# A transformer block with 4-bit feed-forwards on one core: scales of the hidden blocks from GpSimd to VectorE, joint deviations in attention, and an earlier first gate

## The chip, the core and the metric

The kernel runs on one core of one Trainium2 chip, in 32-bit floats. The metric is the device time in microseconds (us). The kernel before takes 273.27 us in the median of three runs (272.75 to 273.39). The engines are named as in the profile: PE (TensorE), DVE (VectorE), ACT (ScalarE), POOL (GpSimd), SP (SyncE). L942 is line 942 of the kernel.

## What is computed

The input is 8 sequences of 512 rows and 128 columns. Three layers are added to it in turn:

```
x = x + 0.5 * ffn(layernorm(x))
x = x + attention(layernorm(x))        # causal, one head, 128 columns
x = x + 0.5 * ffn(layernorm(x))

ffn(x):  h = silu(linear(x, w_gate)) * linear(x, w_up);  return linear(h, w_down)     # 128 -> 352 -> 128
linear(x, w):  both operands first go through a blockwise 4-bit round trip:
    scale = max(max(abs(block of 16)) / 6, 1e-12)
    q = nearest of 0, 0.5, 1, 1.5, 2, 3, 4, 6 to abs(block / scale), times sign, times scale
```

## The kernel before, in words

The whole of x stays on chip in `resid`. Each sequence is four tiles of 128 rows. Every engine has its own program, and engines wait for each other by counting semaphores; within an engine the order is the order in which the program issues instructions. That order is written out by hand in `run_layers`, which every engine walks with its own step functions: `first` (first feed-forward), `attend` (attention) and `last` (last feed-forward). A step has parts 0 to 3 and works on several sequences at different depth.

**Feed-forward.** A sequence is two pairs of tiles (pairs 0 to 15 in the first layer, 16 to 31 in the last). For a pair n: PE multiplies gate into `b_g` and up into `b_u`; ACT takes the silu of `b_g` (`sg`, L693); DVE multiplies it with `b_u` (`hid`, L938); DVE takes the maximum of each block of 16 (`h_amax`, L942); the maxima are multiplied by a constant and bounded from below (`h_down_scale`: 128 x 44 values); DVE takes the reciprocal (`h_inv`, L960) and ACT a rescaled copy (`h_nscale`, L666); POOL multiplies the hidden values by the reciprocals (`h_v`, L506); ACT squares (`b_s`, L703); DVE adds and subtracts a rounding number (`h_sum`, L981, `h_ngrid`, L989); POOL multiplies by the scale (`hq`, L525); PE transposes into `b_g`, ACT copies (`hqT`), and PE multiplies down into `b_d`.

In the first feed-forward `h_down_scale` is made by POOL (`h_down` of its program, L501) for all 16 pairs, and in the last by DVE (L952).

The input rows go through a similar chain: moments and mean_variance on DVE, four small POOL instructions (`inv_std`, L458 to L465, the third a power), `x_normalise` on ACT (`xn`, four instructions), x_largest, x_down and x_inverse on DVE (`x_amax`, `x_down_scale`, `x_inv`), x_quotient on POOL (`x_v`), a square and a rounding number on ACT (`x_magic`), x_add_magic on POOL (`x_sum`, L487), x_take_magic on DVE (`x_ngrid`, L965), x_rescale on POOL (`late_xq`).

**Attention.** `attend` step k handles scores, softmax and mixing of sequence k, four row tiles i = 0 to 3. For the sequences behind it, it also normalises the rows of sequence k + 2 for attention (`att_norm`; `an_scaled` and `an` on POOL) and takes the rows of sequence k - 2 through the chain for the last feed-forward (`ffn_norm`). Of these, 6 of 8 sequences are normalised there (`AHEAD = 6`) and 6 are scaled there (`SCALED = 6`); the others are normalised and scaled in steps of the last feed-forward (`LATE_NORMALISED`, `LATE_SCALED`). In `LATE_SCALED` the entry 1: 5 has no effect before, as sequence 5 is scaled in attention.

**The seam.** After the last sequence's scores, ACT loads the silu table, DVE scales x of sequence 5, the last mixing is added to `resid`, and only then is the first gate written to `b_g`, whose banks the mixing uses.

What the diff touches stands below.

Of the kernel before, what the change touches and what calls it, by code (L numbers as in the profile page):

```python
# [27 lines left out]
def macaron_kernel(nc, x, W_q, W_k, W_v, w_gate, w_up, w_down, out):  # L28
# [20 lines left out]
    with ExitStack() as ctx:  # L49
# [15 lines left out]
        minus_half = sb("minus_half", [P, T])  # L65
        minus_one = sb("minus_one", [P, T])
        eps = sb("eps", [P, T])
# [104 lines left out]
        s_hdown = sem("h_down_scale_by_gpsimd")  # L172
# [39 lines left out]

        class LayerNorm:


            def __init__(self, name):
                self.stats = sb(f"{name}_stats", [P, T, 6])
                self.mean_var = sb(f"{name}_mean_var", [P, T, 2])
                self.nmean = sb(f"{name}_nmean", [P, T])
                self.var_eps = sb(f"{name}_var_eps", [P, T])  # L220
                self.rstd = sb(f"{name}_rstd", [P, T])
                self.nmean_rstd = sb(f"{name}_nmean_rstd", [P, T])
# [6 lines left out]
        def h_largest_done(n):  # L229
            return n + 1 if n < PAIRS * B else 2 * n + 1 - PAIRS * B  # L230

        def wait_h_down(eng, n):
            if n < PAIRS * B:
                eng.wait_ge(s_hdown, n + 1)
            else:
                eng.wait_ge(s_hmath, 2 * n + 2 - PAIRS * B)

        ffn_norm = LayerNorm("ffn_norm")
        att_norm = LayerNorm("att_norm")
# [33 lines left out]
        def run_layers(eng, first, first_rows, attend, last, last_rows, weights):  # L273
# [139 lines left out]
        def _(pool):  # L413
# [39 lines left out]
            def inv_std(norm, n, start):  # L453
# [4 lines left out]
                g.tensor_tensor(norm.var_eps[:, :], norm.mean_var[:, :, 1], eps[:, :], ALU.add).then_inc(norm.s_var, 1)  # L458
                g.tensor_tensor(norm.nmean[:, :], norm.mean_var[:, :, 0], minus_one[:, :], ALU.mult).then_inc(norm.s_var, 1)
                pool.wait_ge(norm.s_var, 2 * n + 1)  # L460
                g.tensor_tensor(norm.rstd[:, :], norm.var_eps[:, :], minus_half[:, :],
                                ALU.pow).then_inc(norm.s_rstd, 1)
                pool.wait_ge(norm.s_var, 2 * n + 2)
                pool.wait_ge(norm.s_rstd, 2 * n + 1)
                g.tensor_tensor(norm.nmean_rstd[:, :], norm.nmean[:, :], norm.rstd[:, :],  # L465
                                ALU.mult).then_inc(norm.s_rstd, 1)

            def an_normalise(b):
                pool.wait_ge(att_norm.s_rstd, 2 * b + 2)
                g.tensor_tensor(an_scaled[:, :, :], tiles(b), att_norm.rstd[:, :].unsqueeze(2).to_broadcast([P, T, D]),  # L470
# [3 lines left out]
                                att_norm.nmean_rstd[:, :].unsqueeze(2).to_broadcast([P, T, D]),  # L474
# [60 lines left out]
            def ffn(base):  # L535
                def step(b, k, new_rows=True, parts=(0, 1, 2, 3)):
# [4 lines left out]
                    if 0 in parts:  # L541
# [5 lines left out]
                        if start and pair(2 * k - 1):  # L547
                            h_down(2 * g - 1, 1, k == 1)
# [14 lines left out]
                    if 2 in parts:  # L563
                        if start and seq(k):
                            h_down(2 * g, 0, k == 0)
# [11 lines left out]
            def att_step(b, k, parts=range(T)):  # L577
                if ahead(k - 2) and 0 in parts:
                    inv_std(ffn_norm, B + b - 2, False)
                if ahead(k - 4) and 1 in parts:  # L580
                    x_add_magic(B + b - 4)
                if seq(k + 2) and 1 in parts:
                    inv_std(att_norm, b + 2, k == -2)
# [4 lines left out]
                if ahead(k - 3) and 3 in parts:  # L588
# [24 lines left out]
        def _(act):  # L613
            s = nc.scalar

            def load_table(function):

                s.activation(function_of_constant[:, :], minus_half[:, :], function).then_inc(s_table, 1)
# [27 lines left out]
            def x_normalise(n, b, par, some=range(T)):  # L646
                act.wait_ge(ffn_norm.s_rstd, 2 * n + 2)
# [13 lines left out]
            def h_scales(n, j, start):  # L661
                wait_h_down(act, n)
# [26 lines left out]
            def silu(n, j, start):  # L689
# [3 lines left out]
                s.activation(sg[:, j, :, :], b_g[:, :, 0:F], ACT.Silu).then_inc(s_silu, 1)  # L693

            def h_square(n, j, bank):
# [3 lines left out]
                elif bank == "scores":  # L699
                    act.wait_ge(s_nmax, 4 * B)  # L700
# [104 lines left out]
            def att_step(b, k, parts=range(T)):  # L805
                for i in parts:
# [31 lines left out]
                    if i == 1 and ahead(k - 2):  # L838
# [24 lines left out]
        def _(dve):  # L863
# [38 lines left out]
            def moments(norm, n, b, start):  # L902

                if not start:
                    dve.wait_ge(norm.s_rstd, 2 * n)
# [40 lines left out]
            def h_down(n, j, start):  # L946
                dve.wait_ge(s_hmath, h_largest_done(n))
# [8 lines left out]
            def h_inverse(n, j, start):  # L956
                wait_h_down(dve, n)
# [62 lines left out]
            def first_ffn_step(b, k, new_rows=True, parts=(0, 1, 2, 3)):  # L1020
                g = b
                x1, x2 = rows_to_scale(0, b, k, new_rows), rows_to_normalise(0, b, k, new_rows)
                if 0 in parts:
# [466 lines left out]
```

## Time and profile before

| what | value |
|---|---|
| median of the runs | 273.27 us |
| time of the profiled execution | 273.19 us |
| its span | 271.4 us |
| PE busy | 238.0 us (88%), 1419 instructions |
| DVE busy | 222.3 us (82%), 593 |
| POOL busy | 208.6 us (77%), 290 |
| ACT busy | 177.0 us (65%), 382 |
| clock of TensorE, mean over the span | 0.987 of full |

The span is the profiled part of the execution; 1.79 us of the time lie around it. Busy shares are averages over stages that differ: start (to 34 us), first feed-forward (to 113 us), attention (to 178 us), last feed-forward (to the end). They say which engines are full somewhere, not which one a stage waits for.

### The profile page before, as it was taken

Reading aid. Unit: us, or ns where it says so; the run is one execution under the profiler, and the core shown is the slowest. Engines: PE = TensorE matmul, PEld = TensorE weight load, DVE = VectorE, ACT = ScalarE, POOL = GpSimd, SP = SyncE. Lnnn points to the kernel's source line nnn. Section 1 sums busy time; section 2 is a strip of 40 time slices with the busy share of each in tenths; the row PEclk is TensorE's granted clock in tenths of the full one; section 3 lists DMA queues with packets and bytes.
Section 4 is the critical chain, followed back from the end, with each engine's and each line's share of the span. In section 5 each row is a group of like instructions: output and inputs, shape, how many; then the busy total and the mean of one; then the engine's idle time right before and its main releaser. Section 6 shows DMA issues by size and latency. Waiting matters only on the chain.

```text
span 271.4 us, 4966 instructions
## 1 busy us (share of the span) xinstructions
PE 238.0 (88%) x1419; PEld 183.6 (68%) x1419; DVE 222.3 (82%) x593; ACT 177.0 (65%) x382; POOL 208.6 (77%) x290
## 2 busy tenths in 40 slices
PE   0492879999999799999999999969789899899995
PEld 0471557787787677887788766845458568668685
DVE  3776999999999766627789997877999898987883
ACT  2545576786786464865679887983757758756562
POOL 4666689999999988635667899727788898896681
PEclk9999599999999999999999999999999999999999
DMA  7800000000000000000000000000000010110104
GB/s 174 243 0 1 0 2 2 0 2 1 0 2 1 0 4 0 0 4 0 0 4 1 0 2 0 5 1 0 0 0 18 24 39 10 32 39 2 39 0 117
DMA packets 7424, 5.24 MB, mean 19 GB/s; under 512 B 294, under 2 KB 6630, under 8 KB 7398
## 3 DMA queue, kind: packets, MB, share of 16 engines
q1 hardware_dynamic: 6822, 4.56, 6.1%
q10 hardware_dynamic: 576, 0.38, 0.6%
q8 instruction: 11, 0.18, 0.3%
q14 instruction: 15, 0.12, 0.1%
HBM read 2.83 MB, written 2.10 MB: 18 GB/s over the span
## 4 chain that ended last, share of the span: by engine, by line
PE 38%; POOL 18%; DVE 17%; issue 15%; ACT 9%; DMA 1%; DVEq 0%; POOLq 0%; ACTq 0%
PE b_d L1330 7%; POOL hq L525 6%; PE b_s L1373 5%; PE b_g L1281 4%; PE b_u L1291 4%; POOL h_v L506 3%; PE b_g L1305 3%; PE b_g L1400 3%; DVE hid L938 2%; ACT xn L649 2%; PE b_u L1387 2%; PE b_x L1438 2%; DVE h_amax L942 2%; POOL resid L533 2%; PE b_g L1242 2%
## 5 line engine op out<-in xcount | busy, mean ns | idle before, releaser
L506 POOL TENSOR_TENSOR h_v<-hid,h_inv 128x704 f32<-128x704 f32 x31 | 43.0, 1387 | 11.3 <-DVE h_inv L960 10.5
L1330 PE MATMUL b_d<-wdT,hqT 128*128 128x128 f32 x372 | 50.3, 277 | 0.5 <-ACT hqT L717 0.5
L1281 PE MATMUL b_g<-wguT,xqT 128*128 128x352 f32 x128 | 45.9, 481 | 5.4 <-ACT hqT L717 2.6
L525 POOL TENSOR_TENSOR hq<-h_ngrid,h_nscale 128x352 f32<-128x352 f32 x63 | 48.2, 786 | 2.4 <-DVE h_ngrid L989 1.9
L1330 PEld LDWEIGHTS b_d<-wdT,hqT 128*128 128x128 f32 x372 | 45.9, 191 | 2.9 <-ACT resid L722 0.7
L1291 PE MATMUL b_u<-wguT,xqT 128*128 128x352 f32 x128 | 44.0, 466 | 0.5 <-DVE hid L938 0.5
L717 ACT ACTIVATE hqT<-b_g 128x384 f32<-128x384 f32 x64 | 27.8, 485 | 10.9 <-PE b_g L1305 10.9
L938 DVE TENSOR_TENSOR hid<-sg,b_u 128x704 f32<-128x704 f32 x32 | 28.1, 877 | 6.9 <-PE b_u L1291 5.1
L693 ACT ACTIVATE sg<-b_g 128x704 f32<-128x704 f32 x32 | 24.0, 749 | 14.6 <-PE b_g L1281 14.4
L1281 PEld LDWEIGHTS b_g<-wguT,xqT 128*128 128x128 f32 x128 | 22.4, 194 | 16.3 <-ACT hqT L717 4.1
L1291 PEld LDWEIGHTS b_u<-wguT,xqT 128*128 128x128 f32 x128 | 23.4, 193 | 13.8 <-DVE hid L938 2.9
L1305 PEld LDWEIGHTS b_g<-ident,hq 128*128 128x128 f32 x192 | 21.6, 141 | 15.5 <-ACT sg L693 8.4
L981 DVE SCALAR_TENSOR_TENSOR h_sum<-b_s,h_v 128x704 f32<-128x704 f32 x31 | 26.9, 867 | 5.9 <-ACT b_s L703 5.9
L1305 PE MATMUL b_g<-ident,hq 128*128 128x128 f32 x192 | 27.9, 278 | 4.3 <-ACT sg L693 2.3
L649 ACT ACTIVATE xn<-resid,ffn_norm_nmean_rstd,ffn_norm_rstd 128x128 f32<-128x128 f32 x64 | 26.8, 484 | 5.9 <-POOL ffn_norm_nmean_rstd L465 5.9
L942 DVE TENSOR_REDUCE h_amax<-hid 128x44 f32<-128x704 f32 x32 | 28.2, 880 | 0.6
L989 DVE SCALAR_TENSOR_TENSOR h_ngrid<-b_s,h_sum 128x704 f32<-128x704 f32 x31 | 27.2, 878 | 0.3
L703 ACT ACTIVATE b_s<-h_v 128x704 f32<-128x704 f32 x31 | 23.6, 762 | 4.7 <-POOL h_v L506 4.6
L666 ACT ACTIVATE h_nscale<-h_down_scale 128x44 f32<-128x44 f32 x32 | 7.5, 236 | 24.3 <-POOL h_down_scale L501 13.2
L1373 PE MATMUL b_s<-anT,aqT 128*128 128x128 f32 (+3 forms) x64 | 21.2, 434 | 0.0
L1167 DVE CUSTOM_DVE_ANT_0 masked<-b_s,above 128x128 f32<-128x128 f32 (+3 forms) x32 | 15.3, 477 | 6.4 <-PE b_s L1373 3.6
L813 ACT ACTIVATE probs<-masked,nmax 128x128 f32<-128x128 f32 (+3 forms) x32 | 17.8, 557 | 3.5 <-DVE nmax L1167 3.2
(125 smaller groups left out, 483.5 us busy)
## 6 DMA issues: line engine op xcount, KB each, us to landing
out<-resid SPq DMA_DIRECT2D x7, 256.0 KB, 2.3
resid<-L_attn_x SPq DMA_DIRECT2D x2, 256.0 KB, 4.8
w_gate_raw<-L_ffn_w_gate SPq DMA_DIRECT2D x1, 176.0 KB
w_up_raw<-L_ffn_w_up SPq DMA_DIRECT2D x1, 176.0 KB
w_down_raw<-L_ffn_w_down ACTq DMA_DIRECT2D x1, 176.0 KB, 5.3
out<-resid SPq DMA_DIRECT2D x1, 128.0 KB, 1.8
out<-resid SPq DMA_DIRECT2D x2, 64.0 KB, 1.6
qkv_raw<-L_attn_W_q ACTq DMA_DIRECT2D x1, 64.0 KB, 2.8
```

Source lines behind the costliest of these rows:

```text
L506: g.tensor_tensor(h_v4[:, j, :].rearrange("p (n k) -> p n k", k=BLOCK), hid[:, j, :, :].rearrange("p t (n k) -> p (t n) k", k=BLOCK), h_in ...
L525: g.tensor_tensor(hq[:, j, t, 0:F].rearrange("p (n k) -> p n k", k=BLOCK), h_ngrid[:, j, t * F:(t + 1) * F].rearrange("p (n k) -> p n k", ...
L649: last = s.activation(xn[:, par, t, :], resid[:, bass.ds(b * T + t, 1), :], ACT.Identity, bias=ffn_norm.nmean_rstd[:, t:t + 1], scale=ffn_ ...
L717: s.activation(hqT[:, n % 2, t, :], b_g[:, t, 0:FC * P], ACT.Copy).then_inc(s_hqT, 1)
L938: v.tensor_tensor(hid[:, j, :, :], sg[:, j, :, :], b_u[:, :, 0:F], ALU.mult).then_inc(s_h, 1)
L942: v.tensor_reduce(h_amax[:, j, :, 0:4], hid[:, j, :, :].rearrange("p t f -> p (t f)").rearrange("p (a c k) -> p a c k", c=4, k=BLOCK), AX. ...
L989: v.scalar_tensor_tensor(halves(h_ngrid, j), b_s[:, :, 0:F], ROUND_BASE, halves(h_sum, j), ALU.add, ALU.subtract).then_inc(s_hgrid, 1)
L1281: last = t_.matmul(b_g[:, t, 0:F], xqT[:, par, c * P:(c + 1) * P], wguT[:, 0, :], start=True, stop=True)
L1291: last = t_.matmul(b_u[:, t, 0:F], xqT[:, par, c * P:(c + 1) * P], wguT[:, 1, :], start=True, stop=True)
L1305: last = t_.transpose(b_g[:, t, c * P:(c + 1) * P], hq[:, j, t, c * P:(c + 1) * P], ident[:, :])
L1330: last = t_.matmul(at, hqT[0:r, j, t, c * P:(c + 1) * P], wdT[0:r, c, :], start=not start and not before_last and c == 0, stop=(c == FC - 1))
L1373: t_.matmul(b_s[:, i % 2, 0:w], aqT[:, par, i * P:(i + 1) * P], anT[:, par, 0:w], start=True, stop=True).then_inc(s_sc, 1)
```

## The change

- **Scales.** `h_down` of POOL is removed; DVE makes `h_down_scale` for every pair. In the first feed-forward its 16 instructions stand on DVE after x_inverse (odd pairs) and after x_take_square (even pairs). ACT and DVE now wait for `s_hmath` alone.
- **Joint deviations.** In attention steps 2 to 5 the two calls of `inv_std` (for `att_norm` and `ffn_norm`) become one, `both_inv_std`, over tensors of twice the columns. It waits for both mean_variance. `x_normalise` of tiles 0 and 1 moves from i = 1 to i = 2 on ACT.
- **Scaled in attention: 5** instead of 6. Sequence 5 is scaled in step 1 of the last feed-forward.
- **First gate.** The gate of pair 16 is written to `b_s` after the last maximum of the scores, ahead of `attend(B, B, ...)`; its silu reads `b_s`, and h_square waits for that silu. The parts of `last` step 0 are interleaved with those of `attend(B, B)`.

```diff
-    SCALED = 6
+    SCALED = 5
+    JOINT = 4
...
             weights("table for feed-forward")
-            attend(B, B, (0, 1, 2))
+            weights("first gate of feed-forward")
             last(0, 0, False, (0,))
+            attend(B, B, (0,))
+            attend(B, B, (1,))
+            attend(B, B, (2,))
+            last(0, 0, False, (1,))
+            last(0, 0, False, (2,))
             attend(B, B, (3,))
-            last(0, 0, False, (1, 2, 3))
+            last(0, 0, False, (3,))
             steps(last, 1, B + 1)
+
+        def gate_bank(n):
+            return b_s if n == PAIRS * B else b_g
...
+            def both_inv_std(q):
+
+                for norm in (att_norm, ffn_norm):
+                    pool.wait_ge(norm.s_mean_var, norm.first_joint + q + 1)
+                    pool.wait_ge(norm.s_rows, norm.first_joint + q)
+                g.tensor_tensor(both_var_eps[:, :, :], both_mean_var[:, :, :, 1],
+                                eps[:, :].rearrange("p (w t) -> p w t", w=2), ALU.add).then_inc(s_both_var, 1)
...
+                g.tensor_tensor(both_rstd[:, :, :], both_var_eps[:, :, :],
+                                minus_half[:, :].rearrange("p (w t) -> p w t", w=2), ALU.pow).then_inc(s_both_rstd, 1)
...
-            def h_down(n, j, start):
-                pool.wait_ge(s_hmath, n + 1)
-                if not start:
-                    pool.wait_ge(s_hns, n - 1)
-                g.tensor_scalar(h_down_scale[:, j, :].rearrange("p (a c) -> p a c", c=4), h_amax[:, j, :, 0:4],
-                                TIE_DOWN / 6.0, LEAST_SCALE, ALU.mult, ALU.max).then_inc(s_hdown, 1)
...
             def att_step(b, k, parts=range(T)):
-                if ahead(k - 2) and 0 in parts:
+                joint = seq(k - 2) and att_norm.joint(b + 2)
+                if ahead(k - 2) and 0 in parts and not joint:
                     inv_std(ffn_norm, B + b - 2, False)
+                if joint and 1 in parts:
+                    both_inv_std(b - 2)
+                elif seq(k + 2) and 1 in parts:
+                    inv_std(att_norm, b + 2, k == -2)
...
-                    if i == 1 and ahead(k - 2):
+                    if i == 2 and ahead(k - 2):
                         act.wait_ge(s_xv, B + b - 3)
                         x_normalise(B + b - 2, b - 2, k % 2, (0, 1))
...
                     if x1:
                         x_inverse(x1[0])
+                    if pair(2 * k - 1):
+                        h_down(2 * g - 1, 1, k == 1)
...
                     if x1:
                         x_take_square(x1[0])
+                    if seq(k):
+                        h_down(2 * g, 0, k == 0)
...
-                    if i == 1 and ahead(k - 3):
+                    if i == 1 and 0 <= k - 3 < SCALED:
                         x_largest(B + b - 3, (k - 3) % 2)
...
+                elif piece == "first gate of feed-forward":
+                    gate(PAIRS * B, 0, B, 0, "scores")
```

## Rows read from the trace of the kernel before

**Rows 1.** Windows, core 0: start:end, us, busy time of each engine (instructions), clock.

```profile
55.20:86.70 31.50, 31.11 (x194) 24.81 (x193) 30.98 (x70) 24.18 (x55) 30.09 (x43) 1.00 0.01 2
```

**Rows 2.** Timeline of POOL, first feed-forward: start, duration, engine, line, operation, output<-inputs.

```profile
72.97 0.36 POOL L501 TENSOR_SCALAR h_down_scale<-h_amax 128x44 f32<-128x44 f32 x1
73.40 1.06 POOL L479 TENSOR_TENSOR x_v<-xn,x_inv 128x512 f32<-128x512 f32 x1
```

**Rows 3.** Timeline of DVE, ACT and PE, one period; in brackets idle before, and releaser.

```profile
59.52 0.89 DVE L938 TENSOR_TENSOR hid<-sg,b_u 128x704 f32<-128x704 f32 x1
...
62.90 0.24 ACT L666 ACTIVATE h_nscale<-h_down_scale 128x44 f32<-128x44 f32 x1 [1.11 <-POOL h_down_scale L501]
...
68.53 1.35 PE L1291 MATMUL b_u<-wguT,xqT 128*128 128x352 f32 x4
...
69.44 0.42 DVE L960 RECIPROCAL h_inv<-h_down_scale 128x44 f32<-128x44 f32 x1
...
69.98 0.89 DVE L938 TENSOR_TENSOR hid<-sg,b_u 128x704 f32<-128x704 f32 x1
```

**Rows 4.** Timeline of DVE and POOL, last feed-forward, around DVE's scale.

```profile
198.78 0.20 DVE L952 TENSOR_SCALAR h_down_scale<-h_amax 128x44 f32<-128x44 f32 x1
...
199.02 0.43 DVE L960 RECIPROCAL h_inv<-h_down_scale 128x44 f32<-128x44 f32 x1
...
199.38 0.89 DVE L981 SCALAR_TENSOR_TENSOR h_sum<-b_s,h_v 128x704 f32<-128x704 f32 x1
...
203.96 1.53 POOL L525 TENSOR_TENSOR hq<-h_ngrid,h_nscale 128x352 f32<-128x352 f32 x2
...
204.66 0.19 DVE L952 TENSOR_SCALAR h_down_scale<-h_amax 128x44 f32<-128x44 f32 x1
204.78 0.89 DVE L989 SCALAR_TENSOR_TENSOR h_ngrid<-b_s,h_sum 128x704 f32<-128x704 f32 x1
```

**Rows 5.** Timeline of POOL and DVE, end of the first feed-forward.

```profile
91.72 0.36 POOL L501 TENSOR_SCALAR h_down_scale<-h_amax 128x44 f32<-128x44 f32 x1
...
97.04 1.39 POOL L506 TENSOR_TENSOR h_v<-hid,h_inv 128x704 f32<-128x704 f32 x1 [0.55 <-DVE h_inv L960]
...
104.00 0.36 POOL L501 TENSOR_SCALAR h_down_scale<-h_amax 128x44 f32<-128x44 f32 x1
...
104.40 0.43 DVE L960 RECIPROCAL h_inv<-h_down_scale 128x44 f32<-128x44 f32 x1 [1.50 <-POOL h_down_scale L501]
...
104.91 1.39 POOL L506 TENSOR_TENSOR h_v<-hid,h_inv 128x704 f32<-128x704 f32 x1 [0.55 <-PE b_g L1305]
```

**Rows 6.** Timeline of DVE and POOL, attention steps 5 and 6.

```profile
154.16 0.29 DVE L1167 CUSTOM_DVE_ANT_0 masked<-b_s,above 128x128 f32<-128x128 f32 x1
...
157.35 0.20 POOL L458 TENSOR_TENSOR ffn_norm_var_eps<-ffn_norm_mean_var,eps 128x4 f32<-128x4 f32 x1
...
157.65 1.02 POOL L461 TENSOR_TENSOR ffn_norm_rstd<-ffn_norm_var_eps,minus_half 128x4 f32<-128x4 f32 x1
...
162.54 0.29 DVE L1167 CUSTOM_DVE_ANT_0 masked<-b_s,above 128x128 f32<-128x128 f32 x1
...
165.76 0.29 DVE L1134 COPY probsT<-b_u 128x128 f32<-128x128 f32 x1 [1.42 <-PE b_u L1387]
...
166.25 0.20 POOL L458 TENSOR_TENSOR ffn_norm_var_eps<-ffn_norm_mean_var,eps 128x4 f32<-128x4 f32 x1
...
171.75 0.29 DVE L1167 CUSTOM_DVE_ANT_0 masked<-b_s,above 128x128 f32<-128x128 f32 x1
```

**Rows 7.** Timeline of DVE and PE, seam to the last feed-forward.

```profile
181.57 0.19 DVE L925 TENSOR_SCALAR x_down_scale<-x_amax 128x33 f32<-128x33 f32 x1 [0.86 <-ACT x_nscale L658]
...
183.46 0.86 PE L1281 MATMUL b_g<-wguT,xqT 128*128 128x352 f32 x2 [1.53 <-DVE resid L1147]
...
185.61 0.89 DVE L938 TENSOR_TENSOR hid<-sg,b_u 128x704 f32<-128x704 f32 x1 [0.81 <-PE b_u L1291]
...
192.20 0.88 DVE L938 TENSOR_TENSOR hid<-sg,b_u 128x704 f32<-128x704 f32 x1
```

More of the change, by code:

```diff
@@ L211, in w_rows, with __init__ @@
             return WR if m < 2 else P
+        both_mean_var = sb("both_mean_var", [P, 2, T, 2])
+        both_nmean = sb("both_nmean", [P, 2, T])
+        both_var_eps = sb("both_var_eps", [P, 2, T])
+        both_rstd = sb("both_rstd", [P, 2, T])
+        both_nmean_rstd = sb("both_nmean_rstd", [P, 2, T])
+        s_both_var = sem("both_var_ready")
+        s_both_rstd = sem("both_rstd_math")
         class LayerNorm:
-            def __init__(self, name):
+            def __init__(self, name, which, first_joint):
                 self.stats = sb(f"{name}_stats", [P, T, 6])
[L218 to L222, printed above, removed]
+                self.mean_var = both_mean_var[:, which, :, :]
+                self.nmean = both_nmean[:, which, :]
+                self.var_eps = both_var_eps[:, which, :]
+                self.rstd = both_rstd[:, which, :]
+                self.nmean_rstd = both_nmean_rstd[:, which, :]
+                self.first_joint = first_joint
                 self.s_stats = sem(f"{name}_stats_done")
@@ L227, in __init__, with joint, alone, wait_rstd @@
                 self.s_rows = sem(f"{name}_rows_ready")
[L229 to L239, printed above, removed]
+            def joint(self, n):
+                return self.first_joint <= n < self.first_joint + JOINT
+            def alone(self, n):
+                return n if n < self.first_joint else n - JOINT
+            def wait_rstd(self, eng, n):
+                if self.joint(n):
+                    eng.wait_ge(s_both_rstd, 2 * (n - self.first_joint) + 2)
+                else:
+                    eng.wait_ge(self.s_rstd, 2 * self.alone(n) + 2)
+        ffn_norm = LayerNorm("ffn_norm", 1, B)
+        att_norm = LayerNorm("att_norm", 0, 4)
         block = ctx.enter_context(nc.Block())
@@ L457, in inv_std @@
                     pool.wait_ge(norm.s_rows, n)
[L458 to L461, printed above, removed]
+                g.tensor_tensor(norm.var_eps, norm.mean_var[:, :, 1], eps[:, 0:T], ALU.add).then_inc(norm.s_var, 1)
@@ L587, in att_step @@
                     an_normalise(b + 2)
-                if ahead(k - 3) and 3 in parts:
+                if 0 <= k - 3 < SCALED and 3 in parts:
                     pool.wait_ge(s_xsum, B + b - 3)
@@ L692, in silu @@
                     act.wait_ge(s_h, n - 1)
-                s.activation(sg[:, j, :, :], b_g[:, :, 0:F], ACT.Silu).then_inc(s_silu, 1)
+                s.activation(sg[:, j, :, :], gate_bank(n)[:, :, 0:F], ACT.Silu).then_inc(s_silu, 1)
             def h_square(n, j, bank):
@@ L1280, in gate @@
                     c = 2 * j + t
-                    last = t_.matmul(b_g[:, t, 0:F], xqT[:, par, c * P:(c + 1) * P], wguT[:, 0, :], start=True, stop=True)
+                    last = t_.matmul(gate_bank(n)[:, t, 0:F], xqT[:, par, c * P:(c + 1) * P], wguT[:, 0, :], start=True, stop=True)
                 last.then_inc(s_gate, 1)
@@ L1338, in step @@
                     start = base == 0
-                    first_bank = "weights" if start else "attention"
+                    first_bank = "weights" if start else "scores"
                     if 0 in parts:
-                        if seq(k):
+                        if seq(k) and (start or k > 0):
                             gate(2 * g, 0, g, k % 2, first_bank if k == 0 else "silu" if k == 1 else "copied")
@@ L1350, in step @@
                         if seq(k):
-                            gate(2 * g + 1, 1, g, k % 2, "silu" if k < 2 else "copied")
+                            gate(2 * g + 1, 1, g, k % 2,
+                                 "attention" if k == 0 and not start else "silu" if k < 2 else "copied")
                         if not start and k == B - 1:
```

53 lines of the change are left out of this document (29 added, 24 removed).

## The prediction

> **What bounds the kernel now.** I read the page's busy line first, then the windows by stage, then the waits, and then the timeline of each engine in the stages. No engine bounds the whole span, so each stage is read by itself.
>
> In the steady part of the first feed-forward (55.2 to 86.7 us, three sequences) three engines are full at once: PE 31.11, DVE 30.98 and POOL 30.09 of 31.5 us [rows 1]. The period, from one `hid` of an odd pair to the next, is 69.98 - 59.52 = 10.46 us [rows 3]. POOL shows no idle there: `x_v` starts 0.43 us after `h_down_scale`, as fast as POOL can follow [rows 2], so its loop is the tightest. ACT waits 1.11 us for POOL's `h_down_scale` at 62.90, where VectorE's h_amax had ended long before. DVE is close behind POOL: only before `hid` at 69.98 has it slack, held by an `up` matmul that ends at 68.53 + 1.35 = 69.88. The reciprocal at 69.44 is followed 0.54 us later [rows 3]; elsewhere one is followed after 199.38 - 199.02 = 0.36 [rows 4]. The slack is thus 0.18 us a period. Once POOL is relieved, DVE sets the pace.
>
> Between 84.9 and 104.9 us, where the first feed-forward runs out and POOL also normalises rows for attention, the numbers differ: DVE waits (1.50 us at 104.40, for POOL's `h_down_scale`, which started at 104.00 behind the attention rows), then POOL waits 0.55 us for DVE's reciprocal. The same ping-pong is at 97.04 [rows 5]. POOL is the bound and the scale's way over it is pure delay.
>
> In attention a step takes DVE 162.54 - 154.16 = 8.38 us at step 5 with almost no gap, and 171.75 - 162.54 = 9.21 in step 6, 1.42 us of it a wait for PE at 165.76. PE had waited for POOL's `an`. POOL's loop over the same work is 166.25 - 157.35 = 8.90 us [rows 6].
>
> At the seam to the last feed-forward, DVE's x_down waits 0.86 us (ACT is loading a table), the mixing into `resid` comes behind it, the gate waits 1.53 us for `resid`, and `hid` of pair 16 starts at 185.61 [rows 7].
>
> **The change, part by part.**
>
> *Scaling of the maxima to DVE, 16 pairs.* POOL loses 16 instructions that hold it for 0.43 us each [rows 2], 6.9 us in all. DVE gains 16. Its price is between two rows of the same instruction in the last feed-forward: 204.78 - 204.66 = 0.12 us when the next instruction does not need it, 199.02 - 198.78 = 0.24 when it does [rows 4]. In the new order an h_add_magic or h_take_magic usually stands between it and the reciprocal, so I take 0.12. A span of POOL is 0.36 where the spacing is 0.43; I use spacings. The Trainium skill (Perfetto Trace Analysis, "GPSIMD Engine Instruction") also says to time GPSIMD by start-to-start spacing and not by span; by spans POOL's relief would be 5.8 us, and neither figure enters the sum directly.
>
> Up to 86.7 us: 12 pairs x 0.12 = 1.4 us more on DVE, less five periods x 0.18 of slack (0.9), and the start-up waits (DVE waits for x work there) take some more. DVE's period becomes 10.46 - 0.18 + 0.24 = 10.52. Net +0.2 us; ends: -1.0 (the order settles on PE, which is free of the 0.3 us it now waits per period) and +2.0 (each costs 0.24). POOL's own loop falls to 10.46 - 0.86 = 9.6 and is covered.
>
> 84.9 to 104.9 us: three scales leave POOL's chain (91.72, one at 96.13, 104.00; [rows 5] has first and last): 3 x 0.43 = 1.29, and the two waits of 0.55 go with them: 2.39 us. The other engines must follow. POOL's attention rows end where the scale starts now, 104.00; two scales and one wait earlier (0.86 + 0.55) that is 102.6. DVE's reciprocal at 104.40 loses its wait of 1.50 and stands at 102.9; the work ahead of it comes earlier by the two scales that POOL no longer does (0.86), and its own scale (0.12) and duration (0.43) are added: ready at 102.6. So h_v of pair 14 starts at about 102.6 instead of 104.91, 2.3 us earlier. For pair 15 DVE's chain max, scale, sum, reciprocal is what is late next, and gives back about 0.1. I take -2.3; ends -1.0 (only the 0.86 of the first two scales reaches PE, and PE is what then ends last) and -2.8.
>
> *Joint deviations, attention steps 2 to 5.* Two groups of four POOL instructions become one on twice the columns. A group costs 0.20 + 0.20 + 1.02 + 0.20 = 1.62 us (the power is 1.02, the addition 0.20 [rows 6]). No row has a power of 8 columns: it is between 1.02 (all fixed) and 2.04 (all per column). POOL's loop goes from 8.90 to 7.3, or to 8.3 at the dear end: both under DVE's 8.38, so the price hardly matters. The joint group starts only when both mean_variance are there, and stands ahead of x_add_magic, so `an` comes 0.6 to 1.6 us earlier than now and the wait of PE for it goes. DVE's waits on the deviations then lie behind an earlier event. Steps 2 and 3 are paced by PE and win nothing. In step 6 the copy at 165.76 starts as early as PE can serve it: PE's own work is late next, and leaves about 0.7 of the 1.42; the x_ngrid that ran into a POOL instruction gains some too. I take -1.15; ends -0.4 and -1.9. The first half of x_normalise moves from piece 1 to piece 2 on ACT: no instruction more; it stands where ACT now waits for the maximum of piece 3, and it lets the exponential of piece 2 go first. Nothing, ends -0.3 and +0.3.
>
> *Sixth block scaled in the feed-forward, first gate early.* The max, scale and reciprocal of x block 13 leave the seam: the 0.86 wait goes and the mixing starts as soon as PE has it. The gate of pair 16 goes to `b_s` (free after the last maximum) before the last probability transposes. It holds PE some 1.2 us, half in an idle spot, and pushes those transposes 0.4. Now the gate's second half, the silu and `up` lie behind the addition into `resid`: 185.61 - 183.46 = 2.15 us. Then the gate and silu are before it and `up` beside it, so `hid` can follow the addition at once; the addition itself gains the 0.86 and loses the 0.4 of the pushed transposes. That is 2.6, less 0.1 for the silu's place behind the table load: `hid` of pair 16 starts 2.5 us earlier, at 183.1 [rows 7]. The three x instructions come back in step 1 of the feed-forward, where DVE is busy: 1.1 us, and about 0.3 more because DVE's x_ngrid then meets POOL's h_v. At `hid` of pair 18 (192.20 now [rows 7]) 1.1 us are left, and ACT, POOL and PE there are equally early. I take -1.1; ends -0.3 and -2.0. The last feed-forward is unchanged and shifts as a whole.
>
> **Sum**, against the profiled execution (span 271.4, its time 273.19, which is 0.08 under the median of the runs, 273.27): 0.2 - 2.3 - 1.15 - 1.1 = -4.35, so 268.8 us.
>
> **Rivals.**
>
> 1. *DVE is the dearer place*: each scale costs 0.24 on the DVE-bound part of the first feed-forward. 12 x 0.24 - 0.9 = 2.0 instead of 0.2: 270.6 us. For it: DVE is already within 0.18 of the period [rows 3]. Against: the spacing of 0.12 [rows 4].
>
> 2. *The shared port* (slower). If the scale on DVE can't run beside a POOL instruction, it waits for the end of one that runs: POOL is busy 30.09 of 31.5 us [rows 1], its instructions there last 1.1 to 1.5, so 0.6 on average, 11 times before the stage is left: +6.6, 275.4 us. It decides from 4.35 / 11 = 0.4 us per scale. Against: at 204.66 a scale took 0.19 us in the middle of POOL's hq that ran from 203.96 for 1.53 us [rows 4]. The Trainium skill (SBUF — State Buffer, "Who interferes with whom") says that a VectorE `tensor_scalar` can enter a two-port mode, and that it and a GpSimd instruction then block each other fully; by that rule this rival would be the forecast, and the trace does not agree with it here.
>
> 3. *Attention keeps its pace*: DVE, not POOL, sets steps 4 to 6, and the wait of 1.42 is refilled by PE. The third term is 0: 270.0 us. For it: 8.38 with hardly a gap.
>
> 4. *PE sets the first feed-forward once POOL is free*: the ACT chain (1.11 us wait) releases the silu and so a PE stall of about 0.3 each period; if DVE hides its additions, five periods give 1.5 more: 267.1 us. Against: DVE's sum of 10.52.
>
> 5. *The gains don't add*: what the first seam gives is waited for at the start of attention (a table load, PE's backlog of down matmuls), and the second seam takes back its gain with the moved x work. Then some 0.7 us are left: 272.5 us.
>
> **How the numbers follow.** The forecast has 0.60; rival 1 0.13, rival 3 0.09, rival 4 0.06, rival 5 0.06, rival 2 0.06. Faster by over 0.3% (0.8 us, about what this measurement can tell from no change) is the forecast with 1, 3 and 4: 0.88; within 0.3% 0.06; slower 0.06. The forecast's own range is 267.3 to 270.2; the range that takes in rivals 1, 3 and part of 4 is 267.0 to 270.9.
>
> **What would show it.** Right: the period of `hid` in the first feed-forward between 10.4 and 10.6 with POOL now idle near 0.9 us of it, and DVE's scale followed within 0.13 us; h_v of pair 14 at about 102.6; no wait of DVE for a POOL scale; the first masked of attention 2.3 us earlier; step 6 of attention near 8 us; `hid` of 16 to `hid` of 18 longer than now by about 1.4 us. Wrong: a period of 10.8 or more, a scale on DVE that lasts 0.5 us or more, a seam that is no shorter.

## The result and the profile after

The changed kernel takes 269.39 us in the median of six runs (268.17 to 269.57), the kernel before 272.92 (six runs, 272.64 to 273.39): ratio 0.986, 95% interval 0.984 to 0.9881. The forecast was 268.8 us. The profiled execution took 269.29 us with a span of 267.5, against 273.19 and 271.4, so both differ by 3.9 us. The medians differ by 3.5. The granted clock is 0.987 of full in both.

The busy line of the page of the changed kernel:

```profile
PE 237.2 (89%) x1419; PEld 183.4 (69%) x1419; DVE 224.4 (84%) x609; ACT 179.3 (67%) x382; POOL 199.2 (74%) x258
```

POOL lost 32 instructions and 9.4 us, DVE gained 16 and 2.1 us. To see where the time went, the two traces are cut at the same landmarks on DVE: the start of `hid` of a pair, and the start of the 128 x 128 `masked` that opens attention step k. A negative difference is time won.

| stretch | before | after | difference | forecast |
|---|---|---|---|---|
| start to `hid` 0 | 19.90 | 19.92 | +0.02 | 0 |
| `hid` 0 to `hid` 12 | 66.82 | 66.57 | -0.25 | +0.2 |
| `hid` 12 to `masked` 0 | 26.69 | 24.47 | -2.22 | -2.3 |
| `masked` 0 to `masked` 7 | 58.34 | 58.24 | -0.10 | -1.15 |
| `masked` 7 to `hid` 18 | 20.45 | 18.95 | -1.50 | -1.1 |
| `hid` 18 to `hid` 31 | 65.06 | 65.45 | +0.39 | 0 |
| `hid` 31 to the last write of `resid` | 11.83 | 11.57 | -0.26 | 0 |

The sum is -3.9. One gain of the forecast is missing nearly whole: that in attention.

**First feed-forward.** The same window as [rows 1] (columns: start:end, us, busy time and instructions of PE, weight loads, DVE, ACT, POOL):

```profile
55.20:86.70 31.50, 31.31 (x195) 24.92 (x194) 31.36 (x77) 24.49 (x55) 28.53 (x37) 1.00 0.01 2
```

DVE is now busy for 31.36 of 31.50 us and POOL for 28.53. The timeline of one period, which answers [rows 3]:

```profile
59.38 0.83 DVE L967 TENSOR_TENSOR hid<-sg,b_u 128x704 f32<-128x704 f32 x1
...
61.73 0.35 DVE L960 RECIPROCAL x_inv<-x_down_scale 128x33 f32<-128x33 f32 x1
61.99 0.14 DVE L981 TENSOR_SCALAR h_down_scale<-h_amax 128x44 f32<-128x44 f32 x1
62.05 0.87 DVE L1010 SCALAR_TENSOR_TENSOR h_sum<-b_s,h_v 128x704 f32<-128x704 f32 x1
62.50 0.24 ACT L695 ACTIVATE h_nscale<-h_down_scale 128x44 f32<-128x44 f32 x1 [0.78 <-POOL hq L555]
62.84 0.42 DVE L989 RECIPROCAL h_inv<-h_down_scale 128x44 f32<-128x44 f32 x1
...
68.54 0.19 DVE L981 TENSOR_SCALAR h_down_scale<-h_amax 128x44 f32<-128x44 f32 x1
68.64 0.88 DVE L1018 SCALAR_TENSOR_TENSOR h_ngrid<-b_s,h_sum 128x704 f32<-128x704 f32 x1
69.44 0.42 DVE L989 RECIPROCAL h_inv<-h_down_scale 128x44 f32<-128x44 f32 x1
69.78 0.83 DVE L967 TENSOR_TENSOR hid<-sg,b_u 128x704 f32<-128x704 f32 x1
```

The second scale holds DVE for 68.64 - 68.54 = 0.10 us. The first is followed after 62.05 - 61.99 = 0.06 us, but this is not its whole price. In the kernel before, `h_sum` stood in its place behind the same reciprocal:

```profile
61.93 0.36 DVE L931 RECIPROCAL x_inv<-x_down_scale 128x33 f32<-128x33 f32 x1
62.20 0.83 DVE L981 SCALAR_TENSOR_TENSOR h_sum<-b_s,h_v 128x704 f32<-128x704 f32 x1
62.95 0.42 DVE L960 RECIPROCAL h_inv<-h_down_scale 128x44 f32<-128x44 f32 x1
```

There `h_sum` was followed after 62.95 - 62.20 = 0.75 us, and now after 62.84 - 62.05 = 0.79. From `x_inv` to `h_inv` it is 1.02 us before and 1.11 after: the first scale costs about 0.10 us too. The reciprocal at 69.44 is followed after 0.34 us instead of 0.54: the slack was used up. The slack was 0.20 a period and the two scales cost 0.20. The period is 69.78 - 59.38 = 10.40 us instead of 10.46; the last 0.06 are at the `hid` behind the reciprocal, whose span is 0.83 instead of 0.89.

**End of the first feed-forward.** POOL, answering [rows 5]:

```profile
102.26 1.39 POOL L536 TENSOR_TENSOR h_v<-hid,h_inv 128x704 f32<-128x704 f32 x1 [0.26 <-DVE h_inv L989]
...
106.28 1.39 POOL L536 TENSOR_TENSOR h_v<-hid,h_inv 128x704 f32<-128x704 f32 x1 [1.14 <-DVE h_inv L989]
```

`h_v` of pair 14 starts 2.65 us earlier than at 104.91. The next one waits for DVE, which is late now, as the forecast had it.

**Attention.** POOL and DVE in the changed kernel, steps 4 to 6:

```profile
143.34 0.29 DVE L1200 CUSTOM_DVE_ANT_0 masked<-b_s,above 128x128 f32<-128x128 f32 x1
...
146.99 1.65 POOL L498 TENSOR_TENSOR both_rstd<-both_var_eps,minus_half 128x8 f32<-128x8 f32 x1
...
150.19 1.04 POOL L507 TENSOR_TENSOR an_scaled<-resid,both_rstd 128x512 f32<-128x512 f32 x1
150.26 1.51 DVE L994 TENSOR_TENSOR x_ngrid<-x_magic,x_sum 128x512 f32<-128x512 f32 x1
151.30 1.37 POOL L510 TENSOR_TENSOR an<-an_scaled,both_nmean_rstd 128x512 f32<-128x512 f32 x1
...
152.59 0.29 DVE L1200 CUSTOM_DVE_ANT_0 masked<-b_s,above 128x128 f32<-128x128 f32 x1
...
161.63 0.29 DVE L1200 CUSTOM_DVE_ANT_0 masked<-b_s,above 128x128 f32<-128x128 f32 x1
...
163.21 0.29 DVE L1167 COPY probsT<-b_u 128x128 f32<-128x128 f32 x1
...
169.20 0.29 DVE L1200 CUSTOM_DVE_ANT_0 masked<-b_s,above 128x128 f32<-128x128 f32 x1
```

and the same two instructions in the kernel before, where DVE's went first:

```profile
152.66 0.69 DVE L965 TENSOR_TENSOR x_ngrid<-x_magic,x_sum 128x512 f32<-128x512 f32 x1
152.73 1.51 POOL L470 TENSOR_TENSOR an_scaled<-resid,att_norm_rstd 128x512 f32<-128x512 f32 x1
```

The steps 4, 5 and 6 took 8.33, 8.38 and 9.21 us before (25.92 in all) and take 9.25, 9.04 and 7.57 after (25.86). Step 6 won 1.64 us, more than forecast; steps 4 and 5 gave 1.58 of it back. In each of these two `x_ngrid` starts 0.07 us behind POOL's `an_scaled` and takes 1.51 us instead of 0.69. It ends 0.54 us after `an_scaled` does (151.77 against 151.23): it waited. POOL's `an`, issued behind it, then took 1.37 instead of 1.04. Before, DVE lost nothing here and POOL lost 0.47 in step 4, where POOL had room; in step 5 `an_scaled` started 1.09 us behind `x_ngrid` and neither lost anything. The `x_ngrid` of step 6 takes 1.25 us in both kernels, beside POOL's `x_v`.

Step 6 won because DVE no longer waits there: the copy that waited 1.42 us for PE [rows 6] stands at 163.21 with less than 0.1 us idle before it. Part of this is only that DVE comes there 1.58 us later, as the runs on attention below show.

**Seam.** DVE and ACT, answering [rows 7]:

```profile
178.47 0.74 ACT L722 ACTIVATE sg<-b_s 128x704 f32<-128x704 f32 x1
...
179.29 0.87 DVE L1180 SCALAR_TENSOR_TENSOR resid<-b_g,rinv,resid 128x128 f32<-128x128 f32 x3
...
180.33 0.88 DVE L967 TENSOR_TENSOR hid<-sg,b_u 128x704 f32<-128x704 f32 x1
...
188.15 0.88 DVE L967 TENSOR_TENSOR hid<-sg,b_u 128x704 f32<-128x704 f32 x1
```

and the same addition in the kernel before, whose `hid` stands at 185.61:

```profile
182.28 0.87 DVE L1147 SCALAR_TENSOR_TENSOR resid<-b_g,rinv,resid 128x128 f32<-128x128 f32 x3
```

The silu now ends at 179.21, before the addition into `resid`, and `hid` of pair 16 starts 180.33 - 179.29 = 1.04 us after the start of the addition instead of 185.61 - 182.28 = 3.33. That is 2.29 us won behind the addition, where 2.15 were forecast; the addition itself comes 0.44 us earlier from `masked` 7, where 0.86 less 0.4 were forecast. From `masked` 7 `hid` of pair 16 comes at 11.13 instead of 13.86 us (-2.73). `hid` of pair 18 is 7.82 us behind it, instead of 6.59: 1.23 are given back.

### The profile page after: what moved, and what is told of

Its sections match the earlier page's. It is cut to its first block, busy times and chain, and to the rows that moved or that the text cites. A ratio compares the mean times of both kernels' runs of the same rounds, so it can differ in the third digit from the quotient of the medians.

```text
span 267.5 us, 4946 instructions
## 1 busy us (share of the span) xinstructions
PE 237.2 (89%) x1419; PEld 183.4 (69%) x1419; DVE 224.4 (84%) x609; ACT 179.3 (67%) x382; POOL 199.2 (74%) x258
## 4 chain that ended last, share of the span: by engine, by line
PE 30%; DVE 27%; POOL 17%; issue 17%; ACT 7%; DMA 1%; DVEq 0%; POOLq 0%; ACTq 0%
DVE hid L967 5%; PE b_s L1411 5%; POOL hq L555 5%; PE b_d L1367 4%; POOL h_v L536 4%; DVE h_amax L971 4%; PE b_u L1425 2%; DVE h_ngrid L1018 2%; PE b_g L1438 2%; PE b_d L1438 2%; PE b_g L1318 2%; DVE ffn_norm_stats L936 2%; PE b_g L1342 2%; DVE x_amax L947 2%; POOL resid L563 2%
## 5 line engine op out<-in xcount | busy, mean ns | idle before, releaser
L1318 PE MATMUL b_g<-wguT,xqT 128*128 128x352 f32 x124 | 44.3, 480 | 4.6 <-ACT hqT L746 2.6
L1318 PEld LDWEIGHTS b_g<-wguT,xqT 128*128 128x128 f32 x124 | 21.8, 194 | 15.0 <-ACT hqT L746 4.1
L722 ACT ACTIVATE sg<-b_g 128x704 f32<-128x704 f32 x31 | 23.2, 750 | 12.2 <-PE b_g L1318 11.9
L678 ACT ACTIVATE xn<-resid,both_nmean_rstd,both_rstd 128x128 f32<-128x128 f32 x64 | 26.9, 484 | 6.0 <-POOL both_nmean_rstd L485 6.0
```

The lines of the kernel that those rows point to most:

```text
L1318: last = t_.matmul(gate_bank(n)[:, t, 0:F], xqT[:, par, c * P:(c + 1) * P], wguT[:, 0, :], start=True, stop=True)
```

## The experiments

The twelve kernels ran in three groups of four, each group on one chip beside the kernel before, whose medians were 272.74 (first group), 273.26 (second) and 272.79 (third). The start-up, up to the first `hid`, takes 19.2 to 20.3 us in the fourteen traces. So each trace is also compared from `hid` 0 to `hid` 31, which has less of this scatter: 237.36 us before, 233.68 after (-3.68).

### The parts, each alone

*scales_only*: the kernel before with the scales on DVE and nothing else.

```diff
+                    if pair(2 * k - 1):
+                        h_down(2 * g - 1, 1, k == 1)
...
+                    if seq(k):
+                        h_down(2 * g, 0, k == 0)
```

> The kernel before with only the scales of the hidden blocks moved to VectorE. Theory A (the gain is where the first feed-forward runs out, since POOL's queue there loses three scales and two hand-overs): first maximum of the scores 2.4 us earlier than 113.41, all of it after 86.7 us, period of hid in the first feed-forward 10.40, and nothing given back later: about 270.5 us against 272.9. Rival B (the gain needs the other parts, since the start of attention is paced by PE and its table load): under 1 us, 272 or more.

270.16 us (269.80 to 270.52), ratio 0.9896 (0.9866 to 0.9926). `hid` 0 to 31: 235.16, -2.20. Attention, 58.31 us, is as before. The first `masked` stands at 110.61. So this part is the larger half of the gain, and all of it falls ahead of attention: 2.44 us from `hid` 0 to `masked` 0, of which 0.26 are given back late in the last feed-forward.

*joint_only*: the kernel before with the joint deviations and the moved x_normalise.

```diff
+    JOINT = 4
...
-                    if i == 1 and ahead(k - 2):
+                    if i == 2 and ahead(k - 2):
```

> The kernel before with only the joint deviations and the later x_normalise. Theory A (POOL's time saved, about 1.0 us a step, is eaten because x_ngrid on DVE now meets an_scaled on POOL and waits for its end): within 0.5 us of before, x_ngrid of 1.5 us twice in attention. Rival C (DVE's own sum sets the steps, and nothing collides): x_ngrid stays at 0.69 and the three steps from 145.8 to 171.7 take the same 25.9 us or a little less.

271.93 us (271.64 to 273.55), ratio 0.998 (0.996 to 1.0): the interval reaches no change. `hid` 0 to 31 -0.11; steps 4 to 6 take 25.87 us. Its DVE timeline shows the same long instruction, so neither the scales nor the seam bring it:

```profile
153.16 1.04 POOL L512 TENSOR_TENSOR an_scaled<-resid,both_rstd 128x512 f32<-128x512 f32 x1
153.23 1.51 DVE L1010 TENSOR_TENSOR x_ngrid<-x_magic,x_sum 128x512 f32<-128x512 f32 x1
```

*seam_only*: the kernel before with the early gate and five sequences scaled in attention.

```diff
-    SCALED = 6
+    SCALED = 5
...
+            weights("first gate of feed-forward")
             last(0, 0, False, (0,))
```

> The kernel before with only five blocks scaled in attention and the first gate early. Theory A (the seam shortens by itself: hid of pair 16 is 2.7 us nearer to the last step of attention, of which 1.2 are given back in step 1 where x of block 5 is scaled): 1.4 to 1.5 us faster, about 271.5 us. Rival D (the seam's gain needs the joint deviations, since ACT reaches the table load late without the moved x_normalise): under 0.7 us.

272.02 us (271.38 to 272.75), ratio 0.9967 (0.9947 to 0.9987). `hid` 0 to 31 -0.98; `masked` 7 to `hid` 16 is 11.48 us (-2.38) and to `hid` 18 19.30 (-1.15). These 1.15, and the 0.7 of the medians, are less than the 1.4 to 1.5 us expected. Alone, the parts give -2.20 - 0.11 - 0.98 = -3.29 of the -3.68 that they give together: they add, with 0.4 us more when together, and rival 5 falls.

*undo_joint*: the changed kernel with the order and the separate deviations of before.

```diff
-    JOINT = 4
+    JOINT = 0
```

> The changed kernel with two separate groups of deviations again, in their old order, and x_normalise of tiles 0 and 1 back in piece 1. Theory A (joint deviations are worth nothing where they stand, for the collision they cause): the three steps of attention from the fifth first maximum to the eighth again 25.9 us, x_ngrid there 0.69, 0.69, 1.24; the seam 0.2 to 0.4 us longer; the kernel 0 to 0.4 us slower than the changed one. Rival (they carry part of the 3.9 us): 270.3 us or more.

268.83 us (268.68 to 269.25), ratio 0.985 (0.982 to 0.9881). Steps 4 to 6 take 25.92 us, and `x_ngrid` 0.69 with `an_scaled` at 1.51 behind it. `hid` 0 to 31 is 0.45 longer than after, and 0.34 of it are in the seam: 19.29 us from `masked` 7 to `hid` 18 against 18.95. With the collision, the joint deviations are worth 0.1 to 0.5 us by the traces. The medians do not show it: this kernel's is 0.56 below the changed kernel's, with a start-up 0.47 us shorter in the trace.

### What holds attention

*take_later*: the changed kernel with `x_ngrid` behind the moments on DVE, near the end of `an_scaled`.

```diff
-                    if i == 3 and ahead(k - 4):
-                        x_take_magic(B + b - 4)
                     if i == 3 and ahead(k - 1):
                         moments(ffn_norm, B + b - 1, b - 1, True)
+                    if i == 3 and ahead(k - 4):
+                        x_take_magic(B + b - 4)
```

> The changed kernel with x_take_magic behind the moments in piece 3 of an attention step on VectorE, so that it is issued 0.8 us later, when an_scaled on POOL is about to end. Theory A (the port costs DVE 0.8 us in each of steps 4 and 5): those two steps take 0.5 to 0.75 us less each, x_ngrid 0.7 to 0.9 us, the kernel 0.8 to 1.4 us faster than the changed one, 268.0 to 268.6 us. Rival C (the steps are set by DVE's sum or by PE's wait for the attention rows): unchanged, 269.4, or slower as POOL's second row instruction is pushed on.

267.53 us (267.24 to 268.58), ratio 0.9815 (0.9781 to 0.9849).

```profile
149.02 0.87 DVE L936 BATCH_NORM_STATS2 ffn_norm_stats<-resid 128x6 f32<-128x128 f32 x4
149.04 1.04 POOL L507 TENSOR_TENSOR an_scaled<-resid,both_rstd 128x512 f32<-128x512 f32 x1
149.80 0.82 DVE L994 TENSOR_TENSOR x_ngrid<-x_magic,x_sum 128x512 f32<-128x512 f32 x1
150.15 1.37 POOL L510 TENSOR_TENSOR an<-an_scaled,both_nmean_rstd 128x512 f32<-128x512 f32 x1
```

The moments, with one SBUF input, fill the time beside `an_scaled` at their usual 0.87 us, and `x_ngrid` takes 0.82. Over the three steps `x_ngrid` takes 0.82 + 0.82 + 0.68 us instead of 1.51 + 1.51 + 1.25, which is 1.95 less, and the steps take 8.35 + 8.16 + 7.82 = 24.33 us instead of 25.86. Steps 4 and 5 lose 0.90 and 0.88 us, more than the 0.5 to 0.75 expected, and step 6 takes 0.25 more. Of the 1.53 us, 0.64 are given back up to `hid` 16.

*changed_again* (the changed kernel itself, no edit) and *take_later_again* ran beside each other in the third group:

> The changed kernel itself, on the same chip as the three that follow, to compare them with. Expected as measured: 269.4 us, within 0.5, 1.2 to 1.6% under the kernel before; period of hid 10.40, two x_ngrid of 1.5 us in attention.

> take_later once more beside the changed kernel on one chip. Theory A (the collision of x_ngrid with an_scaled costs the changed kernel about 1.4 us between its first and last hid): 1.2 to 1.9 us faster than the changed kernel. Rival (the gain of 1.9 in the medians was mostly the chip's start): under 0.7.

269.58 us (268.44 to 269.64), ratio 0.9866 (0.9835 to 0.9897), and 268.77 us (267.91 to 268.88), ratio 0.984 (0.9812 to 0.9867). Their steps 4 to 6 are 25.84 and 24.36 us, and `hid` 0 to 31 233.73 and 232.88. So the swap is worth 0.85 us on the same chip by trace, 0.8 by the medians. This lies between the two expectations (1.2 to 1.9, and under 0.7); in the first group 0.5 us of its lead was gained ahead of `hid` 12. It is the fastest version of the study that computes the layers, below both kernels.

*later_no_joint*: undo_joint with the same swap.

> x_take_magic behind the moments, as in take_later, but with the two separate groups of deviations (old order and place of x_normalise). Theory A (joint deviations pay once the collision is gone): steps 4 to 6 of attention take 1.0 us or more longer than take_later's 24.3 us; the kernel 268.5 to 269.3 us. Rival (the later take alone makes the gain): within 0.4 us of take_later, 267.5.

269.16 us (269.11 to 270.49), ratio 0.9879 (0.9839 to 0.9919); steps 4 to 6 26.03 us, `hid` 0 to 31 234.31. Without the joint deviations the swap wins nothing. With it, they win 26.03 - 24.33 = 1.70 us of attention, 1.4 to 2.0 from `hid` 0 to 31 and 0.4 to 1.6 by the medians (against take_later_again and take_later, in other groups). Where they win it is shown by one instruction of step 6, first in later_no_joint:

```profile
162.86 0.29 DVE L1165 COPY probsT<-b_u 128x128 f32<-128x128 f32 x1 [1.97 <-PE b_u L1423]
```

and then in take_later:

```profile
161.19 0.29 DVE L1167 COPY probsT<-b_u 128x128 f32<-128x128 f32 x1 [0.99 <-PE b_u L1425]
```

Steps 4 and 5 take 8.40 and 8.16 us without the joint deviations, and 8.35 and 8.16 with them: nothing is won there, and DVE is idle for only 0.3 to 0.4 us of each. Step 6 takes 9.46 without and 7.82 with them, and 0.98 of the difference is DVE's wait for PE. So the forecast's gain exists, and lies in step 6, where it was placed; the collision in steps 4 and 5 hid it.

*one_input*: the changed kernel, where attention's `x_ngrid` reads `x_sum` alone and leaves out the subtraction of `x_magic`. It asks whether two SBUF inputs are what waits.

```diff
+                v.tensor_scalar(x_ngrid[:, :], x_sum[:, :], -1.0, ROUND_BASE, ALU.mult, ALU.add).then_inc(s_xgrid, 1)
```

> The changed kernel with x_ngrid in attention computed from x_sum alone (a constant in place of x_magic; the subtraction of the square is left out), so that VectorE reads one tensor of SBUF. Place and order are as in the changed kernel. Theory A (two inputs in SBUF make DVE and POOL exclude each other): the instruction no longer takes 1.5 us beside an_scaled but 0.7 or less, and POOL's an is back at 1.04; steps 4 and 5 shorten by 0.6 to 0.9 us each. Rival (any VectorE instruction of SBUF to SBUF waits there, or a wait of another kind is hidden in the 1.5): it stays at 1.2 to 1.5.

267.91 us (267.72 to 268.39), ratio 0.9823 (0.9791 to 0.9855).

```profile
149.49 1.04 POOL L507 TENSOR_TENSOR an_scaled<-resid,both_rstd 128x512 f32<-128x512 f32 x1
149.56 1.25 DVE L999 TENSOR_SCALAR x_ngrid<-x_sum 128x512 f32<-128x512 f32 x1
150.61 1.10 POOL L510 TENSOR_TENSOR an<-an_scaled,both_nmean_rstd 128x512 f32<-128x512 f32 x1
...
173.73 0.42 DVE L999 TENSOR_SCALAR x_ngrid<-x_sum 128x512 f32<-128x512 f32 x1
```

The theory that two inputs are what waits falls in its simple form: the instruction with one input still waits. It takes 0.42 us alone and 1.25 behind `an_scaled`. The wait, 0.83, is the same as that of the two-input form (1.51 - 0.69 = 0.82); only its own part is shorter. At 0.42 against 0.69 us for the same 512 columns it runs in a faster form. Steps 4 to 6 take 25.07 us. This kernel does not compute the layers' result, and only its times are used. The Trainium skill (SBUF — State Buffer, "Who interferes with whom") names both cases: a VectorE instruction with two SBUF inputs, or with one in a two-port mode, shares an exclusive lock with GpSimd's reads, and whichever is issued first keeps it to its end. The traces agree from both sides (before: POOL 1.51; after: DVE 1.51).

### DVE's scale itself

*scale_twice*: the changed kernel with a second, unused scale after each one of the first feed-forward.

```diff
+                if twice:
+                    v.tensor_scalar(spare[:, j, :].rearrange("p (a c) -> p a c", c=4), h_amax[:, j, :, 0:4],
+                                    TIE_DOWN / 6.0, LEAST_SCALE, ALU.mult, ALU.max)
```

> The changed kernel with each scale of the first feed-forward done twice on VectorE (the second into a spare tensor, 16 more instructions). Theory A (DVE sets the pace of the first feed-forward since POOL is free, and a scale costs the 0.12 us of its spacing): the period of hid grows from 10.40 to 10.63 us, the first maximum of the scores comes 1.3 to 1.6 us later. Rival (DVE has slack, PE sets the 10.40): the period stays within 0.05, later by under 0.5 us.

269.75 us (269.15 to 270.04), ratio 0.9878 (0.9845 to 0.9912).

```profile
59.52 0.83 DVE L968 TENSOR_TENSOR hid<-sg,b_u 128x704 f32<-128x704 f32 x1
...
68.80 0.18 DVE L982 TENSOR_SCALAR h_down_scale<-h_amax 128x44 f32<-128x44 f32 x1
68.90 0.19 DVE L986 TENSOR_SCALAR spare<-h_amax 128x44 f32<-128x44 f32 x1
...
70.14 0.82 DVE L968 TENSOR_TENSOR hid<-sg,b_u 128x704 f32<-128x704 f32 x1
```

The period is 10.62 us instead of 10.40: 0.11 for each scale more. DVE sets the pace, and the price was in the trace of before. From `hid` 0 to `masked` 0 the 16 additional ones cost 1.09 us, less than the 1.3 to 1.6 expected.

*flat_maxima*: the changed kernel with the gap between the groups of maxima taken out.

```diff
-        h_amax = sb("h_amax", [P, 2, 11, 5])
+        h_amax = sb("h_amax", [P, 2, 11, 4])
```

> The changed kernel with the block maxima stored without the gap in each group (pitch 4 in place of 5), so that the scale on VectorE reads and writes runs of 44 numbers. Theory of the port (an instruction of SBUF to SBUF over unbroken runs takes VectorE's fast form, as the 0.42 us of 512 columns in one_input shows, and that form and POOL exclude each other; the gap is what has kept the scale out of it): each scale waits for POOL's instruction, 0.3 to 1.2 us, the period of hid grows by 0.5 us or more and the kernel by 4 to 12 us. Rival (the length or the kind decides, 44 columns are too few): period 10.40, time unchanged.

271.36 us (270.98 to 271.66), ratio 0.9946 (0.9927 to 0.9965): more than half of the gain is gone (1.43 us of changed_again's 3.21 are left). The scale's line in the two traces, first of flat_maxima, then of the changed kernel (ns, shortest, median, longest):

```profile
L981 DVE TENSOR_SCALAR h_down_scale<-h_amax x32: 122/222/991, 22.6 to 257.2; 128x44 f32<-128x44 f32 x32
```

```profile
L981 DVE TENSOR_SCALAR h_down_scale<-h_amax x32: 140/188/201, 23.1 to 255.4; 128x44 f32<-128x44 f32 x32
```

and one of them, in flat_maxima:

```profile
61.05 1.53 POOL L555 TENSOR_TENSOR hq<-h_ngrid,h_nscale 128x352 f32<-128x352 f32 x2
...
62.15 0.47 DVE L981 TENSOR_SCALAR h_down_scale<-h_amax 128x44 f32<-128x44 f32 x1
62.54 0.88 DVE L1010 SCALAR_TENSOR_TENSOR h_sum<-b_s,h_v 128x704 f32<-128x704 f32 x1
```

This scale ends with POOL's hq, at 62.6. Without the gap it can be shorter than any of the changed kernel (0.12 against 0.14 us), but it waits for POOL, up to 0.99 us; the period is 10.72. The expectation of 4 to 12 us was too dear, since only the scales that start beside a POOL instruction wait, and not all of those. With a gap after each group of four it is never longer than 0.20 us. The 11 groups are an odd outermost dimension in the input, while the output is unbroken; the Trainium skill (VectorE: DVE Perf Modes, "Mode 2×_2P") asks for an even outermost dimension, or an odd one that is equal on both sides, for the mode that uses both ports. The two layouts agree with that.

*later_both*: take_later with the same order in the last feed-forward, where `x_ngrid` started behind POOL's `hq` three times and took 1.29, 1.03 and 1.03 us.

```diff
-                        elif x1:
-                            x_take_magic(base + x1[0])
                         if pair(2 * k - 1) and (start or k < B):
                             h_take_magic(2 * g - 1, 1, start and k == 1)
+                        if x1 and not start:
+                            x_take_magic(base + x1[0])
```

> take_later, and in the last feed-forward x_take_magic stands behind h_take_magic too (three places, where x_ngrid takes 1.28, 1.03 and 1.03 us beside POOL). Theory A (a later issue finds POOL's instruction over): x_ngrid 0.7 to 0.8 there and 0 to 0.9 us faster than take_later. Rival (POOL's x_rescale and h_v, which wait for x_ngrid there, come later by 0.8 and PE with them): 0.3 to 1.5 us slower.

269.07 us (268.51 to 269.58), ratio 0.9865 (0.9836 to 0.9894), `hid` 0 to 31 233.64. There `x_ngrid` falls to 0.68 us three times, and nothing is won: `hid` 0 to 31 is 0.8 us longer than in take_later_again, and the median 0.3. That the x work behind it comes later and costs more than the wait saved is the expectation's rival; no run shows which instruction pays.

## Why the prediction was right, and where it was not

**Scale on DVE, steady part: right in mechanism, a little dear.** +0.2 was forecast, -0.25 came. Each scale cost about 0.10 us of DVE where 0.12 was taken, and the slack was 0.20 a period where 0.18 was taken, so the slack covered both scales: 10.40 instead of 10.52. POOL is idle for (31.50 - 28.53) / 3 = 0.99 us a period, as expected (0.9). ACT's wait of 1.11 us for the scale is gone, and one of 0.78 for POOL's hq stands there. Rival 1 (0.24 each) and rival 4 (PE as the bound) fall by scale_twice.

**End of the first feed-forward: right.** -2.3 forecast, -2.22 measured; scales_only has the whole of it. No DVE wait for a POOL scale is left.

**Joint deviations: the step that failed.** The forecast held that `an` comes earlier, that step 6 goes from 9.21 to near 8, and that "the x_ngrid that ran into a POOL instruction gains some too": -1.15. Step 6 took 7.57, and the power over 8 columns 1.65 us, inside the bounds of 1.02 and 2.04. The `x_ngrid` that ran into a POOL instruction gained nothing: 1.25 us before and after. And moving the deviations ahead of x_add_magic moved `an_scaled` in step 4 from 0.07 us behind `x_ngrid` to 0.07 ahead of it, and in step 5 from 1.09 behind to 0.07 ahead. What had cost POOL 0.47 us in one of the steps now costs DVE 0.82 us in two, 1.64 in all, on the engine with hardly a gap. The forecast took the new order on POOL to cost DVE nothing, without a look at what would then stand beside it.

Rival 3 gave the right size (nothing), and half of its cause is right: in steps 4 and 5 DVE has hardly a gap, and later_no_joint and take_later differ there by 0.05 us at most. Its other half, that PE refills the wait of 1.42 in step 6, is not what happened: that wait is under 0.1 in the changed kernel, and the time went into DVE's two waits for POOL.

**Seam: right, but part of it by another cause.** `hid` 16 comes 2.73 us earlier (2.5 forecast), 1.23 are given back in step 1 (1.4 forecast): -1.50 instead of -1.1. In seam_only it is -1.15, and in undo_joint, the changed kernel without the joint deviations, 19.29 us, which is -1.16. So the early gate and the moved scaling give the 1.1 that was forecast for them, and the other 0.34 come with the joint deviations and the later x_normalise (joint_only has 0.21 of it). Through which wait they reach the seam no run shows.

**Last feed-forward.** It did not shift as a whole: it is 0.39 us longer up to `hid` 31, and 0.26 shorter after it. 0.35 of the 0.39 are at one place, here in the changed kernel:

```profile
247.96 1.35 PE L1328 MATMUL b_u<-wguT,xqT 128*128 128x352 f32 x4
...
249.77 0.89 DVE L967 TENSOR_TENSOR hid<-sg,b_u 128x704 f32<-128x704 f32 x1 [1.12 <-PE b_u L1328]
```

The `up` matmul had ended at 249.31, 0.46 us before `hid`. In the kernel before, the one at 251.88 ends at 253.23, and `hid` stands at 253.33. DVE's idle time ahead of this `hid` is 1.12 us in eight of the nine other runs whose DVE program has 609 instructions (0.60 in flat_maxima, where DVE itself is later), and 0.76 to 0.77 in those with 593 (before, joint_only, seam_only) or 625 (scale_twice). The 0.26 us that return go the same way: the stretch behind `hid` 31 is 11.57 or 11.58 us in all ten runs with 609 instructions and 11.82 or 11.83 in the four others. So both go with the length of that program; their cause stays open.

**Rival 2 (shared port): not here, but a true mechanism.** The forecast set it aside by one row, a scale of 0.19 us in the middle of POOL's hq [rows 4], and that was a sound reason for this kernel. It then read the row as a disagreement with the Trainium skill (SBUF — State Buffer, "Who interferes with whom"), and this was wrong: the section ties the two-port mode of a `tensor_scalar` to conditions on its operands, and by those quoted with flat_maxima the layout of `h_amax` does not meet them. flat_maxima shows on what it hangs: the unused fifth element of each group. Without it the price is 271.36 - 269.58 = 1.8 us by the medians of the third group, not the 6.6 that the rival worked out, since 17 of its 32 scales take 0.26 us or less.

The total came within 0.6 us partly by luck: attention fell 1.05 us short of its term, and the steady part (0.45) and the seam (0.4) happened to be better than theirs.

## What to carry to other kernels

When an instruction is moved on GpSimd or VectorE, look at what it will stand beside on the other engine, and in which order they are issued: the second of two that need the shared SBUF port waits out the first (0.82 us here), and it should be the one on the engine with room. Beside a GpSimd instruction put one that did not wait here: the moments, with one SBUF input (0.87 us for four in take_later), or `h_sum`, with one input from PSUM (never over 0.89 us in the changed kernel). Put the one with two SBUF inputs behind it. A small VectorE instruction in a busy loop costs the time by which the work around it moves apart (0.10 us here), not its span of 0.14 to 0.20.

## What the runs showed of the hardware that was not expected

- A one-input `tensor_scalar` over 512 unbroken columns takes 0.42 us alone against 0.69 for the two-input form, and loses 0.83 us behind a POOL instruction of 1.04.
- A gap of one element in the input (44 values in groups of 4 at a pitch of 5) keeps the same instruction free of POOL: 0.14 to 0.20 us always, against 0.12 to 0.99.
- A POOL power takes 1.02 us on 4 columns and 1.65 on 8, where the addition and the multiplication stay at 0.20. By these spans, one over 8 columns is cheaper than two over 4 by 0.39 us.
- The instruction behind a DVE reciprocal is mostly followed about 0.05 us sooner than elsewhere (`h_sum` after 0.75 instead of 0.79 us, a scale after 0.06 instead of 0.10), so one spacing taken there makes a small instruction look cheaper than it is.
